# Sums by source from rows held in SBUF and into two tables; last layer in lagged turns with an accumulating load

**Trace summary.** The page is one execution under the profiler, slowest core; times in us unless marked ns, Lnnn a source line. Parts: engine busy times, 40 slices in busy tenths (PEclk is TensorE's granted clock), DMA queues, the critical chain, the costliest instruction groups (busy, mean ns, idle before and its releaser), DMA issues. The chain is left out here.

```text
span 7088.2 us, 86497 instructions
## 1 busy us (share of the span) xinstructions
PE 3842.5 (54%) x14186; PEld 2390.5 (34%) x14186; DVE 4596.9 (65%) x16158; ACT 1998.7 (28%) x5164; POOL 3140.2 (44%) x3446
## 2 busy tenths in 40 slices
PE   2999977778777840888651300220044643333565
PEld 1565533345333520555431200220033522222444
DVE  5999989953999852788248527821975144444566
ACT  1777721111110200555210434110022200000577
POOL 1760047766432036222652371045276756666222
PEclk9999979965999555888555755665555555555555
DMA  5333311124100431222110693032043112222454
GB/s 199 129 134 133 130 42 27 26 87 134 31 25 25 142 94 53 65 67 69 51 32 21 148 160 111 32 75 43 8 155 122 53 31 32 32 32 32 134 157 150
DMA packets 319479, 571.89 MB, mean 81 GB/s; under 512 B 71167, under 2 KB 102575, under 8 KB 319370
## 3 DMA queue, kind: packets, MB, share of 16 engines
q1 hardware_dynamic: 215882, 430.25, 17.9%
q0 software_dynamic: 103488, 140.52, 10.7%
HBM read 287.96 MB, written 285.30 MB: 81 GB/s over the span
## 5 line engine op out<-in xcount | busy, mean ns | idle before, releaser
L1702 DVE SCALAR_TENSOR_TENSOR work<-psL,w_ring,work 128x128 f32<-128x128 f32 x2352 | 699.8, 340 | 0.0
L1783 POOL DMA_INDIRECT sums_all<-gat_dram,src_slot_i x392 | 381.7, 974 | 586.1 <-PEq L1775 467.2
L1672 ACT ACTIVATE work<-psT 128x128 f32<-128x128 f32 x784 | 214.9, 278 | 1329.6 <-PE psT L1631 1329.6
L1644 PE MATMUL psL<-Wrel,work 128*128 128x512 f32 x784 | 431.9, 632 | 210.2 <-DVE work L1702 195.7
L947 DVE SCALAR_TENSOR_TENSOR work<-carry,in_first,sums_all 128x128 f32<-128x128 f32 x1176 | 433.3, 427 | 72.7 <-PE psT L702 51.6
L810 ACT ACTIVATE work<-psT 128x512 f32<-128x512 f32 x343 | 203.9, 594 | 897.6 <-PE psT L702 897.4
L2010 POOL DMA_INDIRECT U_dram<-work,add_row x196 | 311.3, 1588 | 219.7 <-DMA U_dram<-work,add_row 179.9
L1616 POOL DMA_INDIRECT work<-in_x,src_i x196 | 187.5, 957 | 497.3 <-SPq L1600 437.9
L1631 PE MATMUL psT<-ident,work 128*128 128x128 f32 x784 | 289.2, 374 | 207.6 <-DMA work<-x_dram,src_i 109.3
L1645 PE MATMUL psL<-Wrel,work 128*128 128x512 f32 x784 | 401.6, 594 | 0.0
L1933 DVE SCALAR_TENSOR_TENSOR sums_all<-sums_all,same_ring (+1 forms) x1176 | 377.6, 382 | 21.5 <-DVE same_ring L1923 11.7
(11 more groups left out here) (358 smaller groups left out, 11250.7 us busy)
## 6 DMA issues: line engine op xcount, KB each, us to landing
work<-x_dram SPq DMA_DIRECT2D x245, 256.0 KB, 2.8
x_dram<-sums_all SPq DMA_DIRECT2D x196, 256.0 KB, 2.0
gat_dram<-RW SPq DMA_DIRECT2D x147, 264.0 KB, 2.0
U_dram<-sums_all SPq DMA_DIRECT2D x1, 25872.0 KB, 69.2
sums_all<-U_dram SPq DMA_DIRECT2D x98, 264.0 KB, 2.6
sums_all<-in_x SPq DMA_DIRECT2D x98, 256.0 KB, 2.7
z_dram<-sums_all SPq DMA_DIRECT2D x98, 256.0 KB, 2.0
x_dram<-work SPq DMA_DIRECT2D x98, 256.0 KB, 2.7
```

Of the source, the lines that this page charges most:

```text
L1644: A.matmul(out[:, 0:512], g.T2[j % 2], g.Wrel[layer][:, 0:512], start=True, stop=True)
L1702: ins = V.scalar_tensor_tensor(out, p, w, out, ALU.mult, ALU.add)
L1783: nc.gpsimd.indirect_dma_start(g.sums_all[:, (t + 1) * W:(t + 2) * W], None, g.gat_dram, bass.IndirectOffsetOnAxis(g.src_slot_i[:, t:t + 1 ...
```

**Old kernel.**

- median of 3 runs: 7096.63 us (7087.47 to 7097.89)
- profiled execution: 7089.91 us, span 7088.2 us
- mean granted TensorE clock: 0.679
- busy: PE, DVE, ACT, POOL: 54%, 65%, 28%, 44%
- DMA queues: hardware, software: 17.9%, 10.7% of 16 engines' span
- bytes moved: 571.89 MB

**Reference program.**

```python
x = _layernorm(x + rgcn(x, src, dst, edge_type_8))       # layer 0, two convolutions
x = _layernorm(x + gated_mean(x, src, dst))              # layer 1
x = _layernorm(x + gat_three_layers(x, src, dst))        # layer 2
# layer 3, 4 heads of 32
H = (x @ W).reshape(n, 4, 32).transpose(1, 0, 2)
H_s, H_t = einsum('hnd,hd->hn', H, A_left), einsum('hnd,hd->hn', H, A_right)
s = H_s[:, src] + H_t[:, dst]
s = where(s >= 0, s, 0.2 * s)
s = exp(s - max(s))
denom = zeros((4, n)).at[:, src].add(s)
alpha = s / (denom[:, src] + 1e-8)
agg = zeros((4, n, 32)).at[:, src].add(alpha[..., None] * H[:, dst])
agg = agg + (x @ residual_projection)
out = _layernorm(x + elu(agg))
```

**Patch.**

- The table of sums becomes two, `U_dram[0]` and `U_dram[1]`. They are zeroed in the "mean" and in the "first" gather, each in one of them; setup zeroes nothing.
- The x3 chunks also copy the projected rows into `sums_all` in SBUF (`sums_rows`), by one more ScalarE copy.
- The "left" gather builds a key for each edge (its source, or a spare one), writes the keys to DRAM by tile, reads them back spread over all partitions, and counts for each edge the earlier ones of the same source in its tile; from that comes `add_i`, the table row of each edge.
- `by_source` no longer gathers. Rows of one destination's edges are spread backward from its last slot along the partition, four tiles are compared, weighed and multiplied together, and the adds go to the two tables in turn, each waiting for the one before the last.
- `last_layer` runs in turns of `node_turns`, 8 ahead and 2 behind, each engine's parts taken from different chunks, with 8, 4 or 2 buffers. The second table's rows are added to the first's by an accumulating transfer on POOL's queue. The normalisation takes two `bn_stats` over pairs of rows and no `bn_aggr`, and the product of mean and scale moves from POOL to DVE.

```diff
-            sp.wait_ge(s_const, 1)
-            sp.dma_start(g.U_dram.rearrange("(p b r) w -> p b (r w)", p=P, b=g.ZB),
-                         g.zero_row[:, None, :].to_broadcast([P, g.ZB, g.ZW])).then_inc(s_zero, 16)
...
+                if mode == "x3":
+                    ACTE.activation(slots(g.sums_rows, c), L[:, :, 0:D], ACT.Copy)
...
+    def keys_by_tile(sp):
+        key_rows = g.key_dram.rearrange("(t p) -> t p", p=P)
+        sp.wait_ge(s("key_copied"), 2)
+        sp.dma_start(key_rows[0:P, :], g.keyT[0]).then_inc(s("key_stored"), 16)
+        sp.dma_start(key_rows[P:T, :], g.keyT[1][2 * P - T:P, :]).then_inc(s("key_stored"), 16)
+        sp.wait_ge(s("key_stored"), 32)
+        for k in range(T // half_ring):
+            if k >= 4:
+                sp.wait_ge(s("same_src"), k - 3)
+            sp.dma_start(g.keys7[k % 4], g.key_dram[k * half_ring * P:(k + 1) * half_ring * P][None, :]
+                         .to_broadcast([P, half_ring * P])).then_inc(s(f"keys{k % 4}"), 16)
...
+    zeroed = {"mean": 0, "first": 1}.get(mode)
     with nc.Block() as block:
+        if zeroed is not None:
+            @block.sync
+            def _(sp):
+                sp.wait_ge(s("zeros"), 1)
+                sp.dma_start(g.U_dram[zeroed].rearrange("(p b r) w -> p b (r w)", p=P, b=g.ZB),
+                             g.zero_row[:, None, :].to_broadcast([P, g.ZB, g.ZW])).then_inc(s("zeros_stored"), 16)
+                sp.wait_ge(s("zeros_stored"), 16)
...
+                for t in range(T):
+                    dve.wait_ge(s("prod"), t + 1)
+                    V.tensor_copy(g.a_left[:, t:t + 1, :], g.psL[t % 2][:, None, 0:H]).then_inc(s("read"), 1)
+                    k, j = divmod(t, half_ring)
+                    if j == 0:
+                        dve.wait_ge(s(f"keys{k % 4}"), k // 4 * 16 + 16)
+                        if k >= 2:
+                            dve.wait_ge(s("counted"), (k - 1) * half_ring)
+                        same = g.same7[k % 2]
+                        V.tensor_tensor(same, g.keys7[k % 4].rearrange("p (j f) -> p j f", f=P),
+                                        g.src_key[:, t:t + half_ring][:, :, None].to_broadcast([P, half_ring, P]),
+                                        ALU.is_equal).then_inc(s("same_src"), 1)
+                    if j == 1:
+                        dve.wait_ge(s("same_src"), k + 1)
+                    if k >= 1 or j >= 1:
+                        kk, jj = divmod(t - 1, half_ring)
+                        if t >= 3:
+                            dve.wait_ge(s("counted"), t - 2)
+                        V.scalar_tensor_tensor(g.count_tmp[t % 2], g.same7[kk % 2][:, jj, :], 1.0, g.below[:], ALU.mult, ALU.mult,
+                                               accum_out=g.tmpT[:, t - 1:t]).then_inc(s("counted"), 1)
+                dve.wait_ge(s("counted"), T - 2)
+                V.scalar_tensor_tensor(g.count_tmp[T % 2], g.same7[(T - 1) // half_ring % 2][:, half_ring - 1, :], 1.0, g.below[:],
+                                       ALU.mult, ALU.mult, accum_out=g.tmpT[:, T - 1:T]).then_inc(s("counted"), 1)
+                V.tensor_scalar(g.tmpT2[:], g.src_key[:], -1.0, g.spare[:, 0:1], ALU.mult, ALU.add).then_inc(s("key"), 1)
...
-                after(pool, "sum", k, j)
-                after(pool, "index_out", k, j)
-                if not (first and j == 0):
-                    pool.wait_ge(s("added"), (k * B + j) * 16)
-                pool.sem_inc(s("turn"), 1)
-                nc.gpsimd.indirect_dma_start(g.U_dram, bass.IndirectOffsetOnAxis(g.add_row[j][:, 0:1], 0), g.RS[j], None,
-                                             compute_op=ALU.add).then_inc(s("added"), 16)
...
+            pool.wait_ge(s("masked"), 1)
+            nc.gpsimd.indirect_dma_start(g.sums_all[:, T * W:T * W + D], None, g.gat_dram,
+                                         bass.IndirectOffsetOnAxis(g.dst_slot_i[:, T - 1:T], 0)).then_inc(s("carried"), 16)
+            for i in range(T):
+                k, j = divmod(i, B)
+                if j == 0:
+                    pool.wait_ge(s("sum"), k + 1)
+                if i >= 2:
+                    pool.wait_ge(s(f"added{i % 2}"), i // 2 * 16)
+                t = first_of(k) + j
+                nc.gpsimd.indirect_dma_start(g.U_dram[i % 2], bass.IndirectOffsetOnAxis(g.add_i[:, t:t + 1], 0), g.RS4[k % 2][:, j, :], None,
+                                             compute_op=ALU.add).then_inc(s(f"added{i % 2}"), 16)
+            for i in range(2):
+                pool.wait_ge(s(f"added{i}"), 16 * (T // 2))
...
+                ACTE.activation(g.RS4[k % 2], g.psL[k % 2][:].rearrange("p (j w) -> p j w", j=B)[:, :, 0:W], ACT.Copy).then_inc(s("sum"), 1)
...
+            def spread(k, j):
+                t = first_of(k) + B - 1 - j
+                if t == T - 1:
+                    dve.wait_ge(s("carried"), 16)
+                    return
+                if t < T - 2:
+                    dve.wait_ge(s("row"), T - 2 - t)
+                V.scalar_tensor_tensor(g.sums_all[:, (t + 1) * W:(t + 1) * W + D], g.sums_all[:, (t + 2) * W:(t + 2) * W + D],
+                                       g.same[:, t + 1:t + 2], g.sums_all[:, (t + 1) * W:(t + 1) * W + D],
+                                       ALU.mult, ALU.add).then_inc(s("row"), 1)
+            def same_source(k):
+                t0 = first_of(k)
+                dve.wait_ge(s(f"keys{k % 4}"), k // 4 * 16 + 16)
+                if k >= 2:
+                    dve.wait_ge(s("sump"), k - 1)
...
+                V.tensor_tensor(g.same4[k % 2], g.keys4[k % 4].rearrange("p (j f) -> p j f", f=P),
+                                g.src_key[:, t0:t0 + B][:, :, None].to_broadcast([P, B, P]), ALU.is_equal).then_inc(s("same_src"), 1)
+            def message(k):
+                t0 = first_of(k)
+                dve.wait_ge(s("row"), B * (k + 1) - 1)
+                V.tensor_tensor(g.msg4[k % 2][:, :, 0:D].rearrange("p j (h c) -> p j h c", h=H),
+                                row(t0, B).rearrange("p j (h c) -> p j h c", h=H),
+                                g.ad[:, t0:t0 + B, :, None].to_broadcast([P, B, H, C]), ALU.mult).then_inc(s("msg"), 1)
...
+            mask(0)
+            dve.wait_ge(s("masked"), 1)
+            for k in range(steps + 1):
+                on = k < steps
+                if on:
+                    spread(k, 0)
+                    same_source(k)
+                    spread(k, 1)
+                    if k + 1 < steps:
+                        mask(k + 1)
+                    spread(k, 2)
+                if k >= 1:
+                    message(k - 1)
+                if on:
+                    weights(k)
+                    if k + 1 < steps:
+                        dve.wait_ge(s("masked"), k + 2)
+                    spread(k, 3)
...
+    run = lambda eng, turn: node_turns(eng, n, 8, 2, turn)
...
         def _(pool):
-            def turn(at):
-                c = at(2)
-                if c:
+            def turn(t):
+                c = t.at(4)
+                if c is not None:
                     after(pool, "recip", c)
-                    before(pool, "y", c)
-                    before(pool, "neg", c)
-                    nc.gpsimd.tensor_tensor(g.V[c.h][:].rearrange("p j (h c) -> p j h c", h=H),
-                                            g.UB[c.h][:, :, 0:D].rearrange("p j (h c) -> p j h c", h=H),
-                                            g.den[c.h][:, :, :, None].to_broadcast([P, G4, H, C]), ALU.mult).then_inc(s("agg"), 1)
-                c = at(0)
-                if c:
-                    after(pool, "rs", c)
-                    before(pool, "o", c)
+                    freed(pool, "z", c, 8)
+                    POOL.tensor_tensor(heads(VV[c.slot(8)]), heads(U0[c.slot(8)][:, :, 0:D]),
+                                       DEN[c.slot(4)][:, :, :, None].to_broadcast([P, G4, H, C]), ALU.mult).then_inc(s("agg"), 1)
+                c = t.at(7)
+                if c is not None:
+                    loaded(pool, "u", c, 8)
                     pool.sem_inc(s("turn_pool"), 1)
-                    nc.gpsimd.tensor_scalar(g.nb["a"][c.h][:], g.mv["a"][c.h][:, :, 0], -1.0, None, ALU.mult).then_inc(s("neg_mean"), 1)
-                    after(pool, "neg_mean", c)
-                    nc.gpsimd.tensor_tensor(g.nb["a"][c.h][:], g.nb["a"][c.h][:], g.rs["a"][c.h][:], ALU.mult).then_inc(s("nb"), 1)
-            rounds(pool, NCH, turn)
+                    POOL.dma_start(U0[c.slot(8)], rows(g.U_dram[1], c), accum_op=ALU.add).then_inc(s(f"load_v{c.slot(8)}"), 16)
+            run(pool, turn)
...
         def _(act):
+            def turn(t):
+                c = t.at(2)
+                if c is not None:
+                    after(act, "u", c)
+                    freed(act, "z", c, 4)
+                    ACTE.activation(Gg[c.slot(4)], VV[c.slot(8)], ACT.Relu, scale=-1.0).then_inc(s("neg"), 1)
+                c = t.at(0)
+                if c is not None:
```

(228 more changed lines are left out.)

139 lines of the change are left out of this document (62 added, 77 removed).

**After the run.** Change in run time: -7.4%.

The changed kernel takes 6567.39 us (median, 6564.24 to 6576.82), beside 7097.26 us for the kernel before on the same chip: a ratio of 0.9257, 95% interval 0.9241 to 0.9273, 530 us less. The forecast was 6616 us with a range of 6550 to 6730; two terms of its sum, the sums by source and the last layer, were not of the size that was said.

The account below looks back on a forecast made before the run. Overlapping adds were to bound the sums by source at about 2.1 us a tile, and the last layer to come near its busiest resource, DMA: 7096.6 - 419 - 72 + 10 = 6616 us, range 6550 to 6730.

Parts of the forecast that it names:

- two terms of its sum: Sums by source, 834 us, forecast 419 us less; last layer, 512 us, forecast 72 us less.
- main step: Sums by source: without the gather and with two adds under way, a tile falls from 4.26 to about 2.1 us.
- The wait in that step: Sums by source: 1.00 + 0.46 + 1.12 = about 2.6 us until an add's transfer has landed, beside 1.59 us of issue.
- The failed term: Last layer: 4.5 us a chunk with head and tail, 440 us, 72 less.
- the DMA estimate of 3.5 to 4.4 us: Last layer, a chunk: three transfers at 2.6 us plus the accumulating fourth at 0.9 us or twice that.
- the upper estimate: Last layer: the accumulating transfer costs twice 0.9 us a chunk if it reads and adds slowly.
- The costs elsewhere: Zero stores beside gathers, more VectorE work in the left gather, one more ScalarE copy in x3 chunks: 10 us more.
- The strongest way to the other side: Sums by source stay 834 us, last layer DMA-bound at 559 us: kernel 7154 us; chance of slower 0.02.

**Why the prediction was right in its main step, and where it missed.**

**The main cause: adds to two tables overlap.** The prediction read a tile of the old sums by source as 1.59 us in which POOL issues the add and 2.6 us until the add had landed, since each add waited for the one before, and forecast half of the sum, 2.1 us a tile. It measured 2.18 us. Of the 530 us gained, 390 are in this stage (837 us before, 447 after). With nothing changed but each add made to wait for its predecessor again, the kernel took 6886.5 us instead of 6567.4 and the stage 765 us. Overlap is 318 us, all else in the stage 72 us. That split holds with the gather gone. Two tables with the gather kept were not run; from the old rows its issue of 1.00 us on POOL would have kept a tile at 1.59 + 1.00 = 2.6 us at least, an estimate.

**The wait in that step was misread, and its half came close partly by luck.** The 2.6 us were not the landing alone. An add landed 3.3 us (median) after the start of its issue in the kernel before and in the run with serial adds, and 3.4 us with two under way: it kept its length, but it is only some 1.75 us from the end of an issue of 1.55 us. The rest of the old wait was a ScalarE copy and a VectorE index cast that themselves waited for the landing, and the next issue began 0.8 us after they had started. With these gone, the wait after an issue was 2.27 us in the mean in the serial run (2.10 us in the 148 cases that the transfer ended). The Trainium skill, DMA: Bandwidth & Descriptors, in the section "Anatomy of one DMA — SWDGE (gpsimd) path", puts most of a fixed cost of about 2 us down to completion, after the data have moved; the 1.75 us after the issue are near that figure, and no run here parts moving from completion. A wait of that kind shrinks by overlap, not by less work. Nor do landings set most of the new pace. POOL's own pace is 1.55 us of issue and 0.30 us between two, 1.85 us, and 128 of the 196 adds waited for nothing that the profile names; 67 waited for a transfer, 64 us in all. Every fourth interval is the long one, 2.9 us where the others are 1.9 to 2.1; why is not shown.

**The stage of 447 us was taken too short, 415 us.** The forecast left 3 us for start and end. The first add starts 15 us into the stage, because one gather, the backward spreading, the products and a copy come before it, and the stage ends 7 us after the last add is issued: 19 us more. The pace makes the other 13: 195 intervals of 2.18 us are 425 us, where 196 x 2.1 were put at 412.

**The last layer was mis-sized: 72 us less was forecast, 146 us were measured.** The prediction said that chains across engines with two buffers set the old 512 us, and that turns in which each engine works on a different chunk, with more buffers, bring it near the fullest resource. The runs bear that out. With the last layer of the kernel before put into the changed kernel, without the second table, the kernel took 6726.1 us and that layer 516 us, and its engines were about as busy as in the new form (VectorE 339 us against 332), so it is idle time that went. Turns, buffers and the shorter normalisation came together, and no run parts them. The failed term is the 4.5 us a chunk, a margin on top of the DMA estimate of 3.5 to 4.4 us; the layer took 366 / 98 = 3.73 us a chunk with head and tail. Measured in its middle: a chunk of 3.41 us, and DMA 1.07 x 3.41 = 3.65 us of packet time. The share went above 1, so a share of 1 was no ceiling. The accumulating transfers have 44.0% of the queue time and the three plain ones together 62.9%, 1.50 and 0.71 us each a chunk: the accumulating one costs twice a plain one beside it, and less than the 1.8 us of the upper estimate; the plain ones, too, cost less than the 0.87 us of the kernel before. ScalarE's busy time also came out smaller, 334 us for 366 before with the same 882 instructions, 3.40 instead of 3.74 us a chunk. One of them is as long as it was (an output row 483 ns in both), but they now follow one another without gaps and overlap at their ends.

That the layer stops there is shown by four runs: without the accumulating transfer, without one ScalarE instruction, with a product on POOL four times smaller, and with the last two together, the kernel took 6560 to 6571 us. With the last two together no engine was busy over 259 of 290 us and a chunk still took 3.37 us. VectorE's idle time there was nearly all waits for loads (27.6 us), so the transfers hold the chunk; whether by their rate or by the 6.2 to 6.8 us until they land is open. Without the accumulating transfer it took 3.37 us too, with ScalarE busy 259.9 and VectorE 257.3 of 260 us.

**The costs elsewhere, put at 10 us more, came to 11, which is near by luck, as they are made up otherwise.** The sums by source begin 11 us later. The gather of the left values issues its 196 gathers over 260.1 us instead of 243.8: POOL's issue there takes 1030 ns in the mean where it took 945, where the forecast had named more VectorE work and not its effect on POOL. The kernel up to there ran 5 us ahead, which is less than the 16 us between the fastest and the slowest run of the kernel before. The stores of zeros left the gathers beside them at 244 us each, and the stage with one more ScalarE copy in each chunk took no longer: its stores of rows run over 314 us, before 317. Leaving the zeroing out of setup brought nothing, as was said: without it VectorE is still busy 59 of the 66 us from 47 to 113 us.

**The strongest way to the other side did not come.** It was that the adds land only one after another, so that the stage keeps its 834 us, and that the accumulating load makes the last layer DMA-bound at 5.7 us a chunk. An add came every 2.18 us, and a chunk took 3.41 us.

**What to carry to other kernels.**

A serial chain of accumulating transfers pays each landing in full. A second destination, merged later by a load that adds, overlaps them: here it was worth 318 us, for 637.68 MB moved in the whole change instead of 571.89. Before such a step is priced, read from the timeline what stands between a landing and the next issue; an idle time put down to a transfer can hold other engines' small steps too. Once two are under way, look at the issuing engine's own pace. It is 1.85 us of the 2.18 here, so a third table could win, by an estimate from these rows, no more than the 64 us that POOL still waits for transfers. Before a stage is forecast at its busiest resource, take the bound of each resource from its own rows and don't add a margin on the largest: here that cost half of the term. When several engines of a tuned stage are nearly full (ScalarE and VectorE 99% here), taking work from one can show nothing. Take it from two at once before naming the limit.

**What the runs showed of the hardware.**

- A VectorE instruction with both inputs in SBUF and 512 elements takes 1253 ns beside POOL's product of 1052 ns, and 719 ns when that product is cut to a quarter; the one that reads PSUM and SBUF takes 643 and 642 ns. The Trainium skill, SBUF — State Buffer, "Who interferes with whom", says that a VectorE instruction with two SBUF inputs contends with a GpSimd instruction that reads SBUF, over ports that are locked and not shared out; the 0.5 us lost agrees.
- POOL's issues are longer beside VectorE too. In the left gather POOL's issue takes 0.94 us, and 1.5 to 1.7 us where VectorE's comparison of 896 elements has begun before it. 28 comparisons x 0.6 us = 17 us, an estimate, is about what POOL's busy time grew by there (16 us). No run takes the comparisons out. From the timeline of the changed kernel:

```profile
5706.97 1.09 DVE L1810 TENSOR_TENSOR work<-work,src_key 128x896 f32<-128x896 f32 x1
5707.34 1.54 POOL L1645 DMA_INDIRECT work<-x_dram,src_i  x1 [0.30 <-issue]
```

- With the accumulating transfers beside them, the loads of U and x land 5.4 and 5.8 us after their issue; in the run without those transfers it is 2.7 and 2.8 us.
- The granted TensorE clock is 0.52 in the old last layer, close to its lower level of 1.2 GHz (0.50), and 0.92 in the middle of the new one, mostly the upper level of 2.4 GHz. The same 1176 matmuls stand in 366 instead of 512 us; with the old last layer put back it was 0.50. The clock does not set the chunk: TensorE was busy 167 of 290 us there, and in the run with the product and the ReLU both cut, at 0.89, the chunk was 3.37 us.
